# One core, eight blocks of a state-mixing, gated and quantised layer: the decay vector as one row, held-back bulk loads and a new instruction order

**Profile.** One profiled execution on the slowest core, in us unless ns is written; L12 is line 12 of the kernel. 1 busy time (PEld: TensorE's weight loads), 2 busy tenths in 40 slices (PEclk: granted clock), 3 DMA queues, 4 the chain that ended last, 5 costly groups with the idle time before them and its releaser, 6 DMA issues.

```text
span 139.5 us, 2838 instructions
## 1 busy us (share of the span) xinstructions
PE 125.9 (90%) x970; PEld 120.1 (86%) x970; DVE 101.3 (73%) x234; ACT 72.8 (52%) x138; POOL 78.6 (56%) x92
## 2 busy tenths in 40 slices
PE   6962499999999999999999999999999999999830
PEld 7931399999999999999999999999999999799700
DVE  0268076899889749889679966896689777956573
ACT  0755307963854684548436843684368536612530
POOL 6572142979534660287959456844684495790060
PEclk9998569999999999999999999999999999999995
DMA  2558307002202003020040001000100011002004
GB/s 80 171 164 257 126 21 223 15 4 86 91 8 79 4 8 83 4 63 22 4 137 19 0 0 58 22 0 0 49 33 0 0 40 40 0 0 75 0 0 150
DMA packets 9551, 7.45 MB, mean 53 GB/s; under 512 B 3714, under 2 KB 8642, under 8 KB 9538
## 3 DMA queue, kind: packets, MB, share of 16 engines
q1 hardware_dynamic: 8688, 6.89, 16.0%
q10 hardware_dynamic: 722, 0.34, 1.0%
q0 software_dynamic: 128, 0.07, 0.3%
HBM read 5.19 MB, written 2.10 MB: 52 GB/s over the span
## 4 chain that ended last, share of the span: by engine, by line
PE 81%; DMA 7%; DVE 5%; POOL 3%; issue 2%; ACT 1%; DVEq 0%; POOLq 0%
PE ps_g L277 6%; PE ps_g L279 6%; PE ps_g L278 6%; PE ps_z L277 6%; PE ps_z L279 5%; PE ps_z L278 5%; PE ps_h L304 5%; PE ps_o L277 5%; PE ps_o L278 5%; PE ps_o L279 5%; DMA wcond<-in_wcond,widx 4%; PE ps_y L407 4%; PE ps_y L277 3%; PE ps_y L278 2%; PE ps_y L279 2%; DMA cond<-in_cond 2%
## 5 line engine op out<-in xcount | busy, mean ns | idle before, releaser
L1238 POOL TENSOR_TENSOR o_lo<-o,o_hi 128x512 fp32r<-128x512 f32 x15 | 19.6, 1305 | 19.4 <-ACT o_hi L1015 19.4
L1234 POOL TENSOR_TENSOR gsilu<-gclip,gsig 128x512 f32<-128x512 f32 x16 | 21.0, 1313 | 15.2 <-ACT gsig L1005 15.2
L1015 ACT CAST o_hi<-o 128x512 fp32r<-128x512 f32 x15 | 9.3, 620 | 27.0 <-DVE o L655 27.0
L277 PE MATMUL ps_g<-xnt_hi,win_hi 128*128 128x256 f32 x66 | 19.2, 291 | 0.0
L279 PE MATMUL ps_g<-xnt_hi,win_lo 128*128 128x256 f32 x66 | 18.6, 281 | 0.0
L278 PE MATMUL ps_g<-xnt_lo,win_hi 128*128 128x256 f32 x66 | 18.5, 281 | 0.0
L277 PE MATMUL ps_z<-xnt_hi,win_hi 128*128 128x256 f32 x62 | 18.4, 296 | 0.0
L631 DVE TENSOR_SCALAR gclip<-ps_g 128x512 f32<-128x512 f32 x16 | 11.0, 686 | 9.9 <-PE ps_g L279 9.4
L277 PE MATMUL ps_o<-wout_hi,o_hi 128*128 128x256 f32 x60 | 17.8, 297 | 0.0
L279 PE MATMUL ps_z<-xnt_hi,win_lo 128*128 128x256 f32 x62 | 17.4, 281 | 0.0
L278 PE MATMUL ps_z<-xnt_lo,win_hi 128*128 128x256 f32 x62 | 17.4, 280 | 0.0
(11 more groups left out here) (162 smaller groups left out, 365.4 us busy)
## 6 DMA issues: line engine op xcount, KB each, us to landing
xrow<-in_x SPq DMA_DIRECT2D x8, 256.0 KB, 3.1
out<-xrow SPq DMA_DIRECT2D x7, 256.0 KB, 2.2
win<-in_win SPq DMA_DIRECT2D x4, 256.0 KB, 5.3
wdiag<-in_wcond SPq DMA_DIRECT2D x48, 4.0 KB, 1.6
wout<-in_wout SPq DMA_DIRECT2D x1, 512.0 KB, 7.5
dtrow<-in_dt ACTq DMA_DIRECT2D x1, 256.0 KB, 3.6
wc<-in_wc SPq DMA_DIRECT2D x1, 256.0 KB, 2.9
out<-xrow SPq DMA_DIRECT2D x2, 128.0 KB, 1.8
```

The lines of the kernel that those rows point to most:

```text
L277: mm(dst, stat[0], mov[0], start=start, stop=False, **kw)
L1015: nc.scalar.copy(o_hi[:, p], o[:, p]).then_inc(ohi_done[p], 1)
L1234: nc.gpsimd.tensor_tensor(gsilu[:, p], gclip[:, p], gsig[:, p], ALU.mult).then_inc(gsilu_done[p], 1)
L1238: nc.gpsimd.tensor_tensor(o_lo[:, p], o[:, p], o_hi[:, p].bitcast(F32), ALU.subtract).then_inc(olo_done[p], 1)
```

**Starting point.**

| | before |
|---|---|
| median of 3 runs | 141.13 us (140.14 to 142.0) |
| profiled execution | 141.26 us, span 139.5 us |
| mean granted TensorE clock | 0.963 |
| TensorE matmul busy | 125.9 us, 90% |
| VectorE / GpSimd / ScalarE busy | 101.3 / 78.6 / 72.8 us |

**Task.**

```python
# x (64, 32, 256); cond: each of the 64 batches picks one of 200 matrices (32 x 32)
w = weights[conditions]
h = einsum('bct,bcd->bdt', x, w)                      # mix
xn = (h - mean) * rsqrt(var + 1e-5) * gamma + beta
z, gate = split(einsum('bsd,ed->bse', xn, W_in), 2)   # 512 + 512
o = z * sigmoid(clip(z, -15, 15)) * softmax(-dt) * silu(clip(gate, -15, 15))
x = x + h + einsum('bse,de->bsd', o, W_out)
y = x @ W.T + scalings[a] * ((x @ A[a].T) @ Bm[a].T)  # a: adapter of the batch
scale = max(absmax(y, row), 1e-7) / 127
x = x + float16(round(y / scale) @ weight.T * scale * w_scale + bias)
```

**Change tried.**

`dt` is loaded as one row on one partition instead of a row on 128 partitions and a 128x4 column copy; its softmax is made on that row and TensorE turns it into the 128x4 columns with four one-row transposes into a bank of `ps_g`, which the first gate product then waits for (`dt_w`). SyncE loads both halves of W_in's first pair at once and then waits for a memset of GpSimd that stands behind the issue of the four gathers; before it waited for the landing of the first gather. VectorE takes block 0's low parts ahead of block 1's statistics; GpSimd takes the low parts of W_in's first pair. TensorE's order for block 0 is gate 0, z 0, transpose of block 1, gate 1, z 1. Orders on all engines differ in other places too, in the steady part and at the end; the diff shows those of the beginning and the end, and of the steady part a sample.

```diff
         fbias = sb("fbias", [P, D])
-        dtrow = sb("dtrow", [P, INNER])
-        dtcol = sb("dtcol", [P, CHUNKS])
-        dtmin = sb("dtmin", [P, 1])
-        dtexp = sb("dtexp", [P, INNER])
-        dtsum = sb("dtsum", [P, 1])
-        dtinv = sb("dtinv", [P, 1])
+        dtrow = sb("dtrow", [1, INNER])
+        dtmin = sb("dtmin", [1, 1])
+        dtexp = sb("dtexp", [1, INNER])
+        dtsum = sb("dtsum", [1, 1])
+        dtinv = sb("dtinv", [1, 1])
+        dtsoft = sb("dtsoft", [1, INNER])
         dtw = sb("dtw", [P, CHUNKS])
...
-            sp.wait_ge(in_wcond0[0], 16)
+            sp.dma_start(win[:, 0, 1], t_in["win"][:, 0, 1]).then_inc(in_win[0][1], 16)
+            sp.wait_ge(gathered, 1)
             sp.dma_start(xrow[:, 1], x_dram[1]).then_inc(in_x[1], 16)
-            sp.dma_start(win[:, 0, 1], t_in["win"][:, 0, 1]).then_inc(in_win[0][1], 16)
             sp.dma_start(win[:, 1, 0], t_in["win"][:, 1, 0]).then_inc(in_win[1][0], 16)
             sp.dma_start(win[:, 1, 1], t_in["win"][:, 1, 1]).then_inc(in_win[1][1], 16)
...
+            def decay_transpose():
+                pe.wait_ge(in_ident, 16)
+                pe.wait_ge(dt_soft, 1)
+                for w in range(CHUNKS):
+                    last = nc.tensor.transpose(bank_g[0][:, 0, w:w + 1], dtsoft[0:1, w * P:(w + 1) * P],
+                                               ident[0:1, 0:1])
+                last.then_inc(dt_ps, 1)
...
                 if b == 0:
+                    if p == 0:
+                        pe.wait_ge(dt_w, 1)
                     pe.wait_ge(winlo_done[p][0], 1)
...
 
             def warm_up():
                 pe.wait_ge(warm_set, 1)
-                keep_warm(14)
+                keep_warm(11)
 
             warm_up()
-            keep_warm(4)
             mix_first(0)
             mix_first(1)
+            keep_warm(4)
             xn_transpose_first(0)
+            keep_warm(2)
             xn_transpose_first(1)
+            decay_transpose()
             mix(1)
             keep_warm(4)
-            keep_warm(4)
             w_in_gate(0, 0)
+            w_in_z(0, 0)
+            xn_transpose(1)
             w_in_gate(0, 1)
-            xn_transpose(1)
-            w_in_z(0, 0)
             w_in_z(0, 1)
             mix(2)
             w_in_gate(1, 0)
...
             mix(3)
             w_in_gate(2, 0)
             w_in_z(2, 0)
-            w_in_gate(2, 1)
             w_out(1, 1)
             q_transpose(0)
-            w_in_z(2, 1)
-            xn_transpose(3)
+            w_in_gate(2, 1)
             x1_transpose(1)
             ffn(0)
-            w_out(2, 0)
+            xn_transpose(3)
+            w_in_z(2, 1)
             lora_a(1)
             project(1)
             w_in_gate(3, 0)
...
             mix(5)
             w_in_z(4, 0)
+            w_out(3, 1)
+            q_transpose(2)
             w_in_z(4, 1)
-            q_transpose(2)
-            w_out(3, 1)
...
             w_in_gate(7, 0)
             w_in_z(7, 0)
             w_in_gate(7, 1)
+            q_transpose(5)
             w_out(6, 1)
             w_in_z(7, 1)
-            q_transpose(5)
             x1_transpose(6)
             ffn(5)
             w_out(7, 0)
-            w_out(7, 1)
             lora_a(6)
             project(6)
+            w_out(7, 1)
             x1_transpose(7, 0)
+            lora_b(6)
             x1_transpose(7, 1)
-            lora_b(6)
             lora_a(7, 0)
+            project(7, 0)
             lora_a(7, 1)
-            project(7, 0)
             lora_b(7, 0)
             q_transpose(6)
             project(7, 1)
...
             def decay_weights():
-                dve.wait_ge(dt_exp, 2)
+                dve.wait_ge(dt_exp, 1)
                 nc.vector.reciprocal(dtinv[:, :], dtsum[:, :]).then_inc(dt_inv, 1)
                 dve.wait_ge(dt_inv, 1)
-                nc.vector.tensor_scalar(dtw[:, :], dtcol[:, :], dtinv[:, 0:1], None, ALU.mult).then_inc(dt_w, 1)
+                nc.vector.tensor_scalar(dtsoft[:, :], dtexp[:, :], dtinv[:, 0:1], None, ALU.mult).then_inc(dt_soft, 1)
+
+            def decay_columns():
+                dve.wait_ge(dt_ps, 1)
+                nc.vector.tensor_copy(dtw[:, :], bank_g[0][:, 0, 0:CHUNKS]).then_inc(dt_w, 1)
 
             constants()
             gather_rows()
             decay_minimum()
-            diagonal_first(0)
             dma_states()
             decay_weights()
+            diagonal_first(0)
             diagonal_first(1)
             head_stats_first(0)
             head_stats_first(1)
             normalise_first(0)
             normalise_first(1)
-            x_plus_h_first(1)
-            win_low(0, 0)
             affine_second()
             xn_low_first(0)
+            xn_low_first(1)
+            decay_columns()
             head_stats(1)
-            xn_low_first(1)
-            win_low(1, 0)
+            x_plus_h_first(1)
+            x_plus_h_first(0)
             x_plus_h(1)
             gate_clip(0, 0)
-            win_low(0, 1)
+            win_low(1, 0)
             win_low(1, 1)
-            x_plus_h_first(0)
-            gate_clip(0, 1)
             z_clip(0, 0)
             xn_low(1)
+            gate_clip(0, 1)
             z_clip(0, 1)
             z_silu(0, 0)
             combine(0, 0)
             z_silu(0, 1)
-            la_low()
...
-            gate_clip(1, 1)
             combine(1, 0)
             x_plus_h(2)
             residual(0)
             z_clip(1, 1)
-            ffn_weights()
+            adapter_mask()
+            la_low()
             x1_low(0)
...
             combine(7, 0)
+            gate_clip(7, 1)
+            residual(6)
             z_clip_half(0)
-            residual(6)
+            z_silu_half(0)
             z_clip_half(1)
-            z_silu_half(0)
+            x1_low(6)
+            rescale(5)
             combine_half(0)
             z_silu_half(1)
             combine_half(1)
-            rescale(5)
-            x1_low(6)
             lora_mask(6)
             residual(7, 0)
             residual(7, 1)
             x1_low(7, 0)
+            row_scale(6)
             x1_low(7, 1)
-            row_scale(6)
             lora_mask(7, 0)
             lora_mask(7, 1)
...
-                act.dma_start(dtrow[:, :], t_in["dt"].rearrange("(a d) -> a d", a=1).broadcast_to([P, INNER]))\
-                    .then_inc(in_dtrow, 16)
                 act.dma_start(cols[:, :], t_in["cols"]).then_inc(in_cols, 16)
-                act.dma_start(dtcol[:, :], t_in["dtcol"]).then_inc(in_dtcol, 16)
+                act.dma_start(dtrow[:, :], t_in["dt"].rearrange("(a d) -> a d", a=1)).then_inc(in_dtrow, 16)
                 act.dma_start(gb[:, :], t_in["gb"]).then_inc(in_gb, 16)
...
             def decay():
                 act.wait_ge(consts, 5)
                 nc.scalar.activation(tabtest[:, 0:1], expo[:, 0:1], ACT.Exp)
-                act.wait_ge(in_dtcol, 16)
                 act.wait_ge(dt_min, 1)
                 nc.scalar.activation(dtexp[:, :], dtrow[:, :], ACT.Exp, bias=dtmin[:, 0:1], scale=-1.0,
                                      accum_out=dtsum[:, 0:1]).then_inc(dt_exp, 1)
-                nc.scalar.activation(dtcol[:, :], dtcol[:, :], ACT.Exp, bias=dtmin[:, 0:1],
-                                     scale=-1.0).then_inc(dt_exp, 1)
                 nc.scalar.activation(tabtest[:, 1:2], expo[:, 0:1], ACT.Sigmoid)
 
             loads()
             decay()
             win_high(0, 0)
+            win_high(0, 1)
             affine_first()
             xn_high_first(0)
-            win_high(0, 1)
             xn_high_first(1)
             win_high(1, 0)
             win_high(1, 1)
+            wout_high(0)
             normalise(1)
-            gate_sigmoid(0, 0)
             wout_high(1)
             xn_affine(1)
             xn_high(1)
-            wout_high(0)
+            gate_sigmoid(0, 0)
             z_sigmoid(0, 0)
             gate_sigmoid(0, 1)
             z_sigmoid(0, 1)
-            la_high()
             o_high(0, 0)
-            wc_high()
             o_high(0, 1)
             gate_sigmoid(1, 0)
             z_sigmoid(1, 0)
+            la_high()
+            wc_high()
             o_high(1, 0)
...
         def _(pool):
+            def win_low(p, half):
+                pool.wait_ge(winhi_done[p][half], 1)
+                nc.gpsimd.tensor_tensor(win_lo[:, p, half], win[:, p, half], win_hi[:, p, half].bitcast(F32),
+                                        ALU.subtract).then_inc(winlo_done[p][half], 1)
...
                 pool.wait_ge(idx_done, 1)
                 for t in range(EARLY):
                     gather(t)
+                nc.gpsimd.memset(issued[:, :], 0.0).then_inc(gathered, 1)
 
             clear_diagonals()
             first_power()
             gathers()
             inverse_std_first(0)
             inverse_std_first(1)
+            win_low(0, 0)
             diagonal_second()
+            win_low(0, 1)
             inverse_std(1)
-            gate_silu(0, 0)
```

(120 more changed lines are left out.)

**Outcome.** The kernel now needs 3.6% less time.

The changed kernel is faster: its median is 136.32 us (135.81 to 136.86, 10 runs) against 141.57 us of the kernel before in the same sessions (10 runs); the ratio is 0.9641 with a 95% interval of 0.961 to 0.9672. The profiled execution took 135.42 us with a span of 133.6 us (before: 141.26 and 139.5) at a mean granted clock of 0.985 (0.963). It is the fastest of the changed kernel's runs, 0.9 us under their median, while the profiled execution before lies 0.3 us under its own, so the two traces show 0.6 us more of a gain than the medians.

The account below looks back on a forecast made before the run. The prediction took TensorE to bound the kernel and summed 141.1 - 3.65 (earlier first gate product) - 0.6 (clock) + 0.8 (late loads) - 0.4 (reordered end) = 137.25 us; it predicted 137.2 us, range 135.2 to 139.3.

Parts of the forecast that it names:

- the start hang on the fourth gather: Start of the dense part: fourth gather, 6.09 us in issue and flight, should land near 12 instead of 14.95.
- block 1's mix start 2.25 us earlier: Mix of block 1 on TensorE: starts at 13.6 instead of 15.85, 2.25 us won.
- the late load of block 1's x: Load ahead of block 1's mix: x comes later, near 13.3, and then bounds that mix.
- the softmax of dt only as a chain that ends in time: Softmax chain ahead of the first gate product: should end about 14.4, ahead of its use.
- Half of the warming behind the mix goes: TensorE behind block 1's mix: half of sixteen warming matmuls (2.77 us) go, 1.4 us won.
- the clock was to give 0.6 of a possible 1.7: Block 1's mix and warming: warming matmuls ahead of the transposes may keep the clock up; 0.6 us counted of 1.7.
- gave back 0.8 us for loads that come late: Blocks 1 and 2: bulk loads issued about 2.8 us later can cause waits; 0.8 us allowed.
- The other wait that was forecast, for block 1's normalise on ScalarE: ScalarE: block 1's normalise can wait behind W_out's high part; within the 0.8 us allowed.
- The reordered end: End of the kernel: its new order should give 0.4 us.
- a microsecond by which the dense part starts earlier comes off the end: Dense part on TensorE, busy 89.95 of 90 us: each microsecond of earlier start should shorten the end equally.
- the size of the start: First gate product: starts 3.65 us earlier, at 17.0 instead of 20.7, plus 0.6 us for the clock.

**Why the prediction was right, and which of its sizes were off.**

The forecast was 137.2 us (range 135.2 to 139.3, faster with 0.77); the measured median is 136.32 us, a ratio of 0.9641 (0.961 to 0.9672) to the kernel before. The main cause of the gain is that TensorE's first gate product starts 6.64 us earlier, at 13.78 instead of 20.42 us, and that nearly all of this (5.9 us of the span) reaches the end, because VectorE's cast of the int8 weights was moved out of the way of the earlier start. Three parts of the change bring the earlier start: dt as one row instead of a broadcast, the bulk loads held back behind the gathers, and warming calls at places where they keep the clock up.

- The forecast had the start hang on the fourth gather, which the bulk loads delay. This was right for the kernel before: issue and flight of that gather took 6.09 us and block 1's mix began at 15.85. With nothing changed but that the bulk loads wait until the last gather is issued, no gather took longer than 2.6 us, the mix began at 12.72 and the ratio was 0.9849. In the changed kernel it holds only in part. With the old release of the bulk loads put back into it the fourth gather took 5.13 us again, but GpSimd, which had other work, stood only 0.47 us for it.
- The forecast had block 1's mix start 2.25 us earlier, at 13.6, held by the late load of block 1's x. That was too small: the mix started 3.82 us earlier, at 12.03, and x did not hold it. Two things were mis-sized or left out. The hold was worth more, as the mix at 12.72 shows. And the load of dt had no term: before, it was a 256 KB broadcast, issued in the same moment as the 2.5 KB of `cond` that all gathers need and ahead of the small load `states`. With that broadcast added back to the changed kernel, unused, the use of `cond` moved from 2.41 to 4.08 us, that of `states` from 5.56 to 7.01 and the first product from 13.78 to 15.63, and the ratio to 0.9739. The prediction looked at the softmax of dt only as a chain that ends in time, and not at what its load did to the others. The two gains are not to be added up, since different waits end last in the two kernels.
- Half of the warming behind the mix goes, 1.4 us, and the clock was to give 0.6 of a possible 1.7. The count was right, the clock was undersized. Mix and warming took 1.99 instead of 4.82 us, 2.83 in all, where the prediction had 2.0. With the six warming calls ahead of block 0's transposes taken out, the granted clock was 0.50 from 9 to 15 us, the two took 3.60 us, and the first product came at 15.88.
- The forecast gave back 0.8 us for loads that come late. It was right in size: from the first product to block 7's mix 0.77 us was lost, 0.56 of it before block 2's mix. There TensorE stood 0.43 us; the trace names no cause, but the eight small loads of block 2 were issued until 19.56 and the mix started at 20.78, and with the loads held back in the old kernel a wait of 0.4 us at this place is put down to these loads. The loads themselves came less late than forecast: block 1's x was issued at 8.20 against 7.36, 0.84 us later and not 2.8, as the gathers that they wait for began 1.6 us earlier. The other wait that was forecast, for block 1's normalise on ScalarE, did not hold TensorE.
- The reordered end was to give 0.4 us. It gave nothing. From block 7's mix to the end it is 39.9 us in both traces, and with all later orders but one put back the time from block 2's mix to the end was 112.9 us against 112.8.
- That a microsecond by which the dense part starts earlier comes off the end was taken for granted, and it holds only where nothing on the way meets a load that comes late. In the old kernel with nothing but held-back loads the first product came 3.98 us earlier and the span shrank by 1.6: VectorE met the int8 weights before they had landed, and TensorE stood 1.7 us. With that one cast put back to its old place in the changed kernel TensorE stood 2.7 us and the ratio was 0.9884. The forecast saw neither the trap nor that the change steps around it; that it came out right here was luck.

So the step that failed is the size of the start: 4.25 us forecast (3.65 and 0.6 for the clock), 6.64 in the trace. The time holds less of it, 5.25 us between the medians and 5.84 between the two profiled executions, against 3.9 forecast. One reason is that 0.77 us was given back and the end gave nothing. Another is that the start varies: a trace of the same start code, with the cast put back, had its first product at 14.61 us, because VectorE had waited 0.40 us for a gather ahead of block 0's diagonals and the granted clock had then fallen to 0.50. How much of the remaining spread between 135.8 and 136.9 us comes from there stays open; it was not run for.

**What to carry to other kernels.**

Ahead of the first instruction of a long chain, count every byte that any queue moves, not only the loads of the chain: a 256 KB broadcast cost 1.85 us of the start here, because small loads beside and behind it came late. When a start is pulled forward, list the loads that are issued late and look in every engine's program for the first instruction that needs one: an instruction that has slack in the old trace may have none in the new one, and everything behind it in the program stops with it. When a wait is taken away, look for what ends last in its place: here the wait for the fourth gather gave way to GpSimd's own program and the head of block 0. Judge a reorder in a dense stretch by the holes of the bounding engine: some seventy moved calls did nothing measurable here, one moved call about 3 us.

**What the runs showed of the hardware.**

- A small load was slowed by a large one of another queue. `cond` (2.5 KB) took 3.3 us from issue to landing in the three kernels that have dt's 256 KB broadcast (before, held-back loads alone, broadcast added), and 1.6 to 1.8 us in the five that do not. The Trainium skill, DMA: Bandwidth & Descriptors, section "Issuing engines are not separate DMA queues", says that loads of all engines run on the same 16 DMA engines and interleave; the traces agree, with 3.3 against 1.6 us.
- An indirect gather took 6.09 and 5.13 us from issue to landing in the two kernels that release bulk loads at the first landing (the fourth gather, before and with the old release). In the six kernels that hold them back the longest of the four gathers took 2.5 to 3.5 us.
- Of the five profiles with the inner warming calls, two had TensorE wait 0.9 us for block 0's diagonals and kept a granted clock of 1.00 (the changed kernel, and the one with the later orders of before); three had it wait 2.1 to 2.7 us and fell to 0.50 (of 2.4 GHz, the level of 1.2) between 7 and 9 us, but were back at 1.00 before block 1's mix. The three profiles without those calls ran that mix at 0.50. The Trainium skill, TensorE: Matmul & The Clock Gate, Part 1, states the same two levels. The mean clocks in between (0.76 or 0.85 in a slice of one microsecond) are slices in which it changed.
- A mix of four matmul records took 2.05 us at the lower level and 1.10 at the upper one, so the same code cost nearly 1 us more by the level that the clock had.
